# The output bias of an attention layer: GpSimd addition or one-row matmuls

### What is the reference?

```python
# x: 8 sequences x 512 rows x 256
out = einsum('bhqk,bkd->bhqd', att, v).transpose(0, 2, 1, 3).reshape(B, T, C)
attention = out @ Wo + bo                 # bo: one bias row of 256
x = x + attention                         # attention of layernorm(x)
x = x + experts(layernorm(x))
```

### Which lines change?

GpSimd no longer adds the bias. In the prologue VectorE splits the bias row into two fp32r parts (a rounded value and the rest). Each half sequence's output projection is opened by two matmuls with one row of ones as weights, which put the two parts of the bias into all 512 columns of the bank; the eight fp32 matmuls then accumulate onto them. The buffer of ones is laid into a probability bank that is not yet in use.

```diff
@@ -184,7 +184,8 @@
         brow = sb("brow", [NBIAS, P])
         padrows = sb("padrows", [P, 2 * LIST_ROWS], I32)
         minus_half = sb("minus_half", [P, QT])
-        ones = sb("ones", [P, T])
+        ones = prob[:, T_BANKS - 1, :]
+        bo_parts = sb("bo_parts", [P, 2, D], F32R)
         st = [sb(f"st{i}", [P, QT, 6]) for i in range(2)]
         mv = [sb(f"mv{i}", [P, QT, 2]) for i in range(2)]
         veps = [sb(f"veps{i}", [P, QT]) for i in range(2)]
@@ -260,7 +261,7 @@
         xh_s = [sem("xh_ln1"), sem("xh_ln2")]
         xt_full = [sem("xt_full_ln1"), sem("xt_full_ln2")]
         xt_sb = [sem("xt_sb_ln1"), sem("xt_sb_ln2")]
-        bo_added = sem("bo_added")
+        bo_split = sem("bo_split")
         qkv_full = sem("qkv_full")
         qkv_sb = sem("qkv_sb")
         shuffled = sem("shuffled")
@@ -491,12 +492,6 @@
                 pool.wait_ge(eps_in[n], b + 1)
                 pool.tensor_tensor(rstd[n][:, :], veps[n][:, :], minus_half[:, :], ALU.pow).then_inc(rstd_s[n], 1)
 
-            def add_bo(b):
-                pool.wait_ge(xh_s[0], QT * b + QT)
-                xb = xres[:, bass.ds(QT * b, QT), :]
-                pool.tensor_tensor(xb, xb, bob[:, :].unsqueeze(1).broadcast_to([P, QT, D]),
-                                   ALU.add).then_inc(bo_added, 1)
-
             def scatter_ids(b):
 
                 pool.wait_ge(route, ROUTE * b + ROUTE)
@@ -515,12 +510,9 @@
                 rsqrt(0, 0)
                 pool.wait_ge(setup_in, 16 * NSETUP)
                 rsqrt(0, 1)
-                add_bo(0)
                 pool.wait_ge(list_init, 16)
 
             def step(s, par, a, d, ln):
-                if a:
-                    add_bo(s + 1)
                 if d:
                     rsqrt(1, s - 1)
                 if ln:
@@ -865,7 +857,6 @@
             def residual(b, u):
 
                 dve.wait_ge(wo_full, 2 * b + u + 1)
-                dve.wait_ge(bo_added, b + 1)
                 two = xres[:, bass.ds(QT * b + 2 * u, 2), :]
                 dve.tensor_tensor(two, M[u][:, :].rearrange("p (i d) -> p i d", i=2), two, ALU.add)\
                    .then_inc(x2_s, 1)
@@ -971,7 +962,7 @@
             def prologue():
                 dve.memset(padrows[:, :], PAD).then_inc(prep, 1)
                 dve.memset(minus_half[:, :], -0.5).then_inc(prep, 1)
-                dve.memset(ones[:, :], 1.0).then_inc(prep, 1)
+                dve.memset(ones, 1.0).then_inc(prep, 1)
                 for v in Va:
                     dve.memset(v[:, :, HD:32], 1.0).then_inc(prep, 1)
                 dve.memset(zeros8[:, :], 0.0).then_inc(prep, 1)
@@ -1002,6 +993,10 @@
                 heads_second(0)
                 ln_apply(0, 1, 0)
                 ln_apply(0, 1, 1)
+                dve.tensor_copy(bo_parts[96:128, 0, :], bob[96:128, :]).then_inc(bo_split, 1)
+                dve.wait_ge(bo_split, 1)
+                dve.tensor_tensor(bo_parts[96:128, 1, :], bob[96:128, :], bo_parts[96:128, 0, :].bitcast(F32),
+                                  ALU.subtract).then_inc(bo_split, 1)
                 for n in range(S_BANKS):
                     maxima(0, n)
                 split_maxima(0)
@@ -1358,11 +1353,16 @@
 
             def output(b, u):
                 pe.wait_ge(ott_sb, KD * b + 2)
+                pe.wait_ge(bo_split, 2)
+                settle(pe, b)
+                for part in range(2):
+                    pe.matmul(M[u][:, :], khl[96:97, 0:P], bo_parts[96:97, part, :].unsqueeze(1).broadcast_to([1, 2, D]),
+                              start=(part == 0), stop=False, skip_group_check=True)
                 for j in range(2):
                     for k in range(KD):
                         at = P * (2 * u + j)
                         last = pe.matmul(M[u][:, D * j:D * j + D], oT2[:, k, at:at + P], wo[:, k, :],
-                                         start=(k == 0), stop=(k == KD - 1))
+                                         start=False, stop=(k == KD - 1), skip_group_check=True)
                 last.then_inc(wo_full, 1)
 
             def router(b):
```

### Where does the old version spend its time?

One profiled execution on the slowest core, in us unless ns is written; L12 is line 12 of the kernel. 1 busy time (PEld: TensorE's weight loads), 2 busy tenths in 40 slices (PEclk: granted clock), 3 DMA queues, 4 the chain that ended last, 5 costly groups with the idle time before them and its releaser, 6 DMA issues.

```text
span 1199.6 us, 24365 instructions
## 1 busy us (share of the span) xinstructions
PE 1033.9 (86%) x6849; PEld 801.3 (67%) x6903; DVE 770.4 (64%) x1688; ACT 497.9 (42%) x955; POOL 368.7 (31%) x381
## 2 busy tenths in 40 slices
PE   3779899797898979989883299999999999999996
PEld 1546565564655646566543189898989898898995
DVE  5966766776767777787325275757575757556553
ACT  1034444344343444434450055454445444544542
POOL 3000102103012040210222544545454545454542
PEclk9779999998999999989896599999999999999998
DMA  7241020210202112020001232333232323322211
GB/s 232 53 136 25 22 71 3 53 36 16 77 4 53 36 24 69 4 62 28 21 19 35 86 98 42 73 68 102 39 102 39 101 37 72 74 35 33 42 31 15
DMA packets 51415, 65.02 MB, mean 54 GB/s; under 512 B 10592, under 2 KB 40098, under 8 KB 51092
## 3 DMA queue, kind: packets, MB, share of 16 engines
q1 hardware_dynamic: 35364, 46.30, 12.8%
q0 software_dynamic: 15984, 17.86, 9.2%
HBM read 33.91 MB, written 18.02 MB: 43 GB/s over the span
## 4 chain that ended last, share of the span: by engine, by line
PE 63%; DVE 17%; issue 8%; DMA 4%; ACT 4%; SPq 2%; DVEq 1%; POOL 1%; ACTq 0%; POOLq 0%
PE S L1488 13%; PE PV L1510 7%; PE S L1510 7%; PE S L1289 6%; PE PV L1340 6%; PE T L1306 5%; PE T L1229 4%; DVE nmax L842 3%; PE T L1319 3%; PE M L1229 3%; PE M L1364 2%; PE M L1260 2%; PE S L1291 2%; DMA out<-yrow,slot_now 2%; PE M L1372 1%
## 5 line engine op out<-in xcount | busy, mean ns | idle before, releaser
L632 ACT ACTIVATE prob<-T 128x512 f32<-128x512 f32 x320 | 189.1, 598 | 262.0 <-PE T L1306 260.2
L842 DVE TENSOR_REDUCE nmax<-S 128x1 f32<-128x384 f32 (+3 forms) x352 | 208.7, 635 | 72.1 <-PE S L1291 70.9
L1488 PE MATMUL S<-W,xgT 128*128 x852 | 217.5, 404 | 9.5 <-DVE xgT L1165 8.5
L1289 PE MATMUL S<-KS,Q 128*128 128x384 f32 (+3 forms) x512 | 165.9, 387 | 38.5 <-DMA Q<-qlo 18.7
L1306 PE MATMUL T<-Q,K 128*128 128x384 f32 (+3 forms) x512 | 188.0, 437 | 10.1 <-DMA Q<-mT 10.1
L725 ACT ACTIVATE hTs<-hT 128x512 fp32r<-128x512 f32 x142 | 88.7, 624 | 251.4 <-DVE hT L1193 251.4
L1488 PEld LDWEIGHTS S<-W,xgT 128*128 128x128 f32 x852 | 156.9, 190 | 44.7 <-issue 13.7
L574 POOL DMA_INDIRECT out<-yrow,slot_now x71 | 114.8, 1617 | 168.7 <-DVE yrow L1182 158.1
L1193 DVE TENSOR_TENSOR hT<-T,biasT 128x512 f32<-128x512 f32 x142 | 91.3, 684 | 115.8 <-PE T L1229 115.8
L492 POOL TENSOR_TENSOR rstd<-veps,minus_half 128x4 f32<-128x4 f32 x16 | 16.4, 1027 | 422.6 <-DVE veps L757 422.6
L1289 PEld LDWEIGHTS S<-KS,Q 128*128 128x128 f32 x512 | 105.4, 209 | 49.5 <-issue 27.1
(11 more groups left out here) (156 smaller groups left out, 1380.1 us busy)
## 6 DMA issues: line engine op xcount, KB each, us to landing
raw<-in_L_ffn_W SPq DMA_DIRECT2D x16, 1024.0 KB, 4.9
Q<-qhi SPq DMA_DIRECT2D x128, 64.0 KB, 2.0
xres<-in_L_attn_x SPq DMA_DIRECT2D x8, 512.0 KB, 4.6
Q<-qlo SPq DMA_DIRECT2D x64, 64.0 KB, 2.0
out<-xres SPq DMA_DIRECT2D x8, 512.0 KB, 2.9
xn_rows<-xh SPq DMA_DIRECT2D x8, 512.0 KB, 2.9
xg<-xn_rows,tok_now POOLq DMA_INDIRECT x71
out<-yrow,slot_now POOLq DMA_INDIRECT x71
```

The source lines that it names most:

```text
L632: act.activation(prob[:, k, :], TT[k % 2][:, :], ACT.Exp).then_inc(exps, 1)
L842: dve.tensor_reduce(nmax[:, qt, h:h + nh], S[n % 3][:, 0:nh * w].rearrange("p (h w) -> p h w", h=nh), AX.X, ALU.max, negate=True).then_inc ...
L1289: pe.matmul(S[n % 3][:, w * i:w * i + w], QQ[par][:, h // 2, P * qt:P * qt + P], KS[h % 2][:, 0:w], start=True, stop=True)
L1488: last = pe.matmul(S[c][:, :], xgT[par][rows][:, P * k:P * k + P], Wf[:, bass.ds(2 * WE * half + WE * part + F * k + 512 * c, 512)], start ...
```

### What were the times without the change?

| | |
|---|---|
| median of 3 runs | 1203.82 us (1203.38 to 1204.63) |
| the profiled execution's own time | 1201.34 us |
| its span in the profile | 1199.6 us |
| busy: TensorE matmul / VectorE / ScalarE / GpSimd | 86% / 64% / 42% / 31% |
| mean granted TensorE clock | 0.951 of full speed |
| attention stage (to the last residual addition) | about 636 us of the span |
| chain that ended last, by engine | PE 63%, DVE 17%, issue 8%, DMA 4% |
| chain, line of the output projection (L1364) | 2% of the span |
| bias addition on GpSimd (L497) | 8 times, 2.34 to 2.68 us each |

### Faster or slower?

The kernel now needs 0.73% more time.

The change makes the kernel slower: 1211.09 us median of 7 runs (1206.91 to 1216.99) against 1203.38 us of 7 runs of the kernel before (1200.33 to 1204.63), ratio 1.0073 with a 95% interval of 1.0047 to 1.0098. The profiled execution of after took 1214.73 us, 3.6 us over its median, and its span is 1212.9 us; so the two profiles lie 13.3 us apart where the medians lie 7.7 us apart, and sums from the profiles have to be read with that in mind.

The account below looks back on a forecast made before the run. Bound: a chain alternating between VectorE, the stacking transfers and TensorE. Terms: -9 us (addition removed) + 5.5 us (matmuls) + 0.6 us (prologue), about -3 us, giving 1200.8 us, range 1195 to 1207.5 us.

Parts of the forecast that it names:

- the price of a matmul: In the output projections: 0.23 us per added 512-column matmul, 32 in all, 7.4 us if each is paid in full.
- some of the delay would meet other waits: At the output projection: part of the matmuls' delay meets waits for VectorE's maxima, so 5.5 us counted of 7.4 us.
- The return of GpSimd's addition: In VectorE's query rotation: removing the addition returns 9 us of 9.8 us of stops in five of eight sequences.
- the way to a slower kernel: In the attention steps: stacking transfers become the limit, stops return about 5 us, matmuls and prologue paid in full: 1206.8 us.
- The prologue's two new VectorE instructions: In the prologue, where VectorE is the limit: two instructions with half the split's columns add about 0.6 us.

### Why was the prediction wrong?

**The outcome and its main cause.** I predicted about 3 us less, 1200.8 us, and the kernel became 7.7 us slower. The main cause is the form of the bias matmuls: they use one row of TensorE among matmuls that use 128. With the same matmuls made over all 128 rows the kernel took 1204.4 us, a ratio of 1.0010 (0.9996 to 1.0025) to the kernel before; with one row 1211.1 and 1212.8 us; with 32 rows 1211.3 us. Where GpSimd's addition was kept beside the matmuls, the form made about the same difference: 1214.3 us over 128 rows against 1221.1 us with one row. So 7 to 8 us, nearly all of the loss against the kernel before, hang on the form. The forecast was off by over 10 us; the rest, 1204.4 us over 128 rows where I had forecast 1200.8 us, isn't due to the form.

**The step that failed: the price of a matmul.** I took 0.23 us for each of the 32 new matmuls, the time on the chain of a 512-column matmul among others of its form: 7.4 us at most, of which I counted 5.5 us because some of the delay would meet other waits. Measured from the start of the matmul ahead to the start of the matmul behind, a half sequence's output projection took 2.66 us with the one-row pair and 1.85 us without it: 0.81 us, 13.0 us over the 16 half sequences. Over 128 rows the pair cost 0.47 us, which is what I had priced. The other 0.34 us, 5.4 us in all, are spent on going from the 128-row form to the one-row form and back: the first one-row matmul started later behind the matmul ahead of it (0.16 us against 0.04 us), and the projection's first weight load, which runs ahead under the matmuls otherwise, began only at 234.95 us, 0.66 us after the pair had started, with the projection at 234.96 us. The Trainium skill says in "TensorEngine Tiling (Array Packing)", section "Key Properties", that a change of the tiling mode drains the engine. The trace agrees with its 0.34 us, if the one-row form is such a mode; that it is stands in no row. That other waits take in part of the delay held only in part: to the kernel with neither addition nor matmuls (1206.5 us, less 3 us of an altered expert part) the one-row pair added 8 to 9 us of its 13.0 us, but beside the kept addition it added more than that, 18 us.

**The return of GpSimd's addition.** VectorE had stopped beside GpSimd's addition in five of the eight sequences, and I counted 9 of these 9.8 us as returned. I was right that the removal ends the stops: the longest rotation instruction fell from 3.11 to 0.69 us. The Trainium skill's "SBUF — State Buffer", section "Terms", says that VectorE and GpSimd share a port pair, and that the loser is blocked for the whole instruction; 2.85 us instead of 0.68 us beside an addition of 2.66 us agrees. But the return isn't the sum of the stops. In the changed kernel, counted from each step's first projection matmul, VectorE split the queries 2.2 to 2.5 us earlier in four steps, and the raw scores of these steps began 1.6, 0.1, 0.2 and 2.4 us earlier. In three of the four the DMA transfers that stack the split queries for the scores took up the rest: the time from the split to the first score was 8.0 to 8.2 us, against 5.9 to 6.1 us where nothing disturbed it, and in two of the three a code load (a packet of instructions on a DMA queue of its own) lay among the transfers. I had named this as the way to a slower kernel: without the stops the transfers become the limit, and the stops return about 5 us. In the profile of the changed kernel the four steps began their scores 4.4 us earlier together, so this part of it was seen; it doesn't explain the loss, since it had the matmuls at 7.4 us. With the addition taken away and no matmuls in its place, the kernel took 1206.5 us against 1203.1 us, 3 us of them in the expert part, which the missing bias can change. So the removal alone returned nothing that can be measured, and the 9 us of the forecast failed there; beside the matmuls, with the addition put back at 1221.1 us, it returned 8 to 10 us.

**What small terms did.** The prologue's two new VectorE instructions took 0.29 and 0.42 us, 0.7 us where I had estimated 0.6 us.

**What stays open.** The terms don't add up. The addition is worth 8 to 10 us when either pair of matmuls is there and nothing when none is, and beside the addition a pair costs 12 us (128 rows) or 18 us (one row) where its local price is 7.5 or 13.0 us. The profiles show two things that could make the difference, code loads among the transfers, and stretches in which TensorE runs at 1.2 GHz, such as one with a pair and its projection that took 4.72 instead of 2.49 us; both differ from one execution to the next, and no run here separates them. The clock goes some way: over whole runs the mean granted clock was 0.950 in the kernel before and with the 128-row pair, and 0.946 with one or 32 rows. By the scatter among runs of one kernel, 0.6 us for each 0.001, that is an estimated 2 us, which with the 5.4 us of the two changes of form would make the 7 to 8 us. Whether the form lowers the clock isn't shown; with neither addition nor matmuls it was about as low, 0.9465.

### What carries over to other kernels?

- Before one-row or few-row matmuls are put into a dense stream of 128-row ones, price the two changes of form (0.34 us for the two together here, at full clock), not only the columns; here an identity of 128 rows as weights, with the row copied to every partition, took the loss away.
- A stop that is removed ahead of transfers is worth only what the transfers let through (2.2 to 2.5 us per step became 0.1 to 2.4 us here): find what else runs on the DMA queues in the time to which they move, code loads included.
- Gains and prices that are read off one profile needn't add: the same addition was worth 0 or 10 us, depending on what stood beside it.

### What did the runs show of the hardware?

- A pair of 512-column matmuls over 1 or 32 rows among 128-row ones took 0.81 and 0.79 us more of TensorE's time, over 128 rows 0.47 us, and the projection's weight load didn't run ahead across the change of form. At the change from 128 to 32 columns of weights, in the kernel before, the next matmul started after 0.16 us where 0.04 to 0.07 us is usual.
- In the 21 of 48 stretches in which a code load started among transfers of 64 KB, it took 6.6 to 10.1 us from the split to the first score, against 5.9 to 6.1 us undisturbed. With the addition taken away, two issues that took 1.23 us before took 2.77 us in one such step, and TensorE waited 4.52 instead of 2.04 us for the transfers. That the loads are the cause isn't shown.
